# First stage of a fused audio-tower kernel: half of the frequencies, ScalarE normalisation, and last units carried into the second stage

### What does this kernel compute?

```python
h = conv(transpose(x), w_dw, 7 taps, 'SAME', one channel each) + b_dw
h = einsum('od,bds->bos', w_pw, h) + b_pw
h = relu(h)
h = reduce_window(h, max, 2 positions -> 1)          # 256 -> 128
y = real(fft2(transpose(h)))                         # over 128 positions and 192 channels
mu, var = mean(y, -1), var(y, -1)
h = (y - mu) * rsqrt(var + EPS) * gamma + beta
```

### What does the change do?

1. Only the channel frequencies 0 to 96 are made (2 x 97 columns instead of 2 x 192). The second transform makes the frequencies 0 to 95 with cosine and sine, and 96 to 191 by reading the same `Z` backwards with cosine and minus sine.
2. The 64 upper channels of both rows share one pointwise output, one pool and one relu, instead of one for each row.
3. The normalisation goes from VectorE to ScalarE (scale and bias), with one GpSimd chain for both rows of a unit, on two values a partition: add, negated mean, power, product.
4. ScalarE makes tap 0 ahead of the relu. Each unit's second transform has a bank of its own for both rows.
5. Normalisation and gamma/beta of the last two units run beside the second stage; its row statistics wait for the rows that they read.

```diff
-        wpw = sb("wpw", [128, 3, 256])
-        fd = sb("fd", [128, 2, 2 * C])
-        fs = sb("fs", [128, 2, T])
+        wpw = sb("wpw", [128, 3, 320])
+        fd = sb("fd", [128, 3, 2, C // 2 + 1])
+        fs = sb("fs", [128, 3, T])
...
             def a_pointwise(u):
+                cv0, cv1, w = a["cv0"][u.slot], a["cv1"][u.slot], a["wpw"]
+                full, rest = PS[:, 2 * u.slot, :], PS[:, 2 * u.slot + 1, 0:S]
                 after(pe, "last_tap", u, per=2)
+                after(pe, "pooled", u, back=2, per=2, k=1)
+                mm(full, w[:, 0, 0:128], cv0[:, :, :], True, False)
                 for p in range(2):
-                    bank = PS[:, 2 * u.slot + p, :]
-                    after(pe, "pooled", u, back=2, per=2, k=p + 1)
-                    for m in range(2):
-                        o, k = bank[:, m * S:m * S + S], slice(m * 128, m * 128 + 128)
-                        mm(o, a["wpw"][:, 0, k], a["cv0"][u.slot][:, p, :], True, False)
-                        last = mm(o, a["wpw"][:, 1 + p, k], a["cv1"][u.slot][:, :], False, True)
-                    last.then_inc(s["pointwise"], 1)
+                    last = mm(full[:, p * S:(p + 1) * S], w[:, 1 + p, 0:128], cv1[:, :], False, p == 1)
+                last.then_inc(s["pointwise"], 1)
+                after(pe, "pooled", u, back=2, per=2, k=2)
+                mm(rest, w[:, 0, 192:320], cv0[:, 0, :], True, False)
+                mm(rest, w[:, 0, 128:256], cv0[:, 1, :], False, False)
+                mm(rest, w[:, 1, 192:320], cv1[:, :], False, True).then_inc(s["pointwise"], 1)
...
-                    mm(PS[:, 4 + p, 0:2 * C], h[:, 0, :], a["fd"][:, 0, :], True, False)
-                    mm(PS[:, 4 + p, 0:2 * C], h[:, 1, :], a["fd"][:, 1, :], False, True)\
-                        .then_inc(s["dft_c"], 1)
+                    mm(o, h0[:, p, :], a["fd"][:, 0, :, :], True, False)
+                    mm(o, h1[:, 0, :], a["fd"][:, 1 + p, :, :], False, True).then_inc(s["dft_c"], 1)
...
-                for p in range(2):
-                    after(pe, "z_copied", u, per=2, k=p + 1)
-                    after(pe, "y_normed", u, back=1, per=2, k=p + 1)
-                    mm(PS[:, 6 + p, 0:C], a["fs"][:, 0, :], a["Z"][p][:, 0:C], True, False)
-                    mm(PS[:, 6 + p, 0:C], a["fs"][:, 1, :], a["Z"][p][:, C:2 * C], False, True)\
-                        .then_inc(s["dft_t"], 1)
+                y = PS[:, 6 + u.slot, 0:2 * C].rearrange("p (s c) -> p s c", s=2)
+                low, high = y[:, :, 0:C // 2], y[:, :, C // 2:C]
+                cos, sin, minus_sin = (a["fs"][:, k, :] for k in range(3))
+                up, down = slice(0, C // 2), slice(C // 2, 0, -1)
+                after(pe, "z_copied", u, per=2)
+                after(pe, "y_normed", u, back=2, per=2)
+                mm(low, cos, a["Z"][:, :, 0, up], True, False)
+                mm(low, sin, a["Z"][:, :, 1, up], False, True)
+                mm(high, cos, a["Z"][:, :, 0, down], True, False)
+                mm(high, minus_sin, a["Z"][:, :, 1, down], False, True).then_inc(s["dft_t"], 1)
...
+            def a_norm(u):
+                for p in range(2):
+                    i, rs = 2 * u.slot + p, a["rs"][u.slot]
+                    after(act, "a_nb", u)
+                    after(act, "h_A", u, back=2, per=2, k=p + 1)
+                    act.activation(a["yn"][i][:, :], PS[:, 6 + u.slot, p * C:(p + 1) * C], ACT.Identity,
+                                   bias=rs[:, 3, p:p + 1], scale=rs[:, 1, p:p + 1]).then_inc(s["y_normed"], 1)
...
-            pipelined(act, B // 2, 2, 2, [(a_copy, 3), (a_relu, 2), (fold_made, 2), (a_tap_, 0), (fold_read, 0),
-                                          (a_last_product, 0)])
-            phase_end(act, "act", 1)
+            pipelined(act, B // 2, 2, 2, [(a_copy, 3), (a_mark, 3), (a_tap_, 0), (a_relu, 2), (fold_made, 2), (not_last(a_norm), 4),
+                                          (fold_read, 0), (a_last_product, 0)])
+            phase_end(act, "act", 1, marked=True)
...
+                                     (only(2, lambda: a_norm(sixth)), 0), (only(3, lambda: a_norm(seventh)), 0)], behind=2)
...
             def a_pool(u):
...
+                i = 2 * u.slot
+                for k, width in ((0, 2 * S), (1, S)):
+                    after(dve, "pointwise", u, per=2, k=k + 1)
+                    after(dve, "relu", u, back=2, per=2, k=k + 1)
+                    dve.tensor_reduce(a["hp"][i + k][:, 0:2 - k, :].rearrange("p s t -> p (s t)"),
+                                      PS[:, i + k, 0:width].rearrange("p (t two) -> p t two", two=2), AX.X, ALU.max)\
+                        .then_inc(s["pooled"], 1)
...
-            def a_norm(u):
-                for p in range(2):
-                    i = 2 * u.slot + p
-                    after(dve, "a_rstd", u, per=2, k=p + 1)
-                    after(dve, "h_A", u, back=2, per=2, k=p + 1)
-                    dve.tensor_scalar(a["yn"][i][:, :], PS[:, 6 + p, 0:C], a["mv"][i][:, 0:1], a["rs"][i][:, 1:2],
-                                      ALU.subtract, ALU.mult).then_inc(s["y_normed"], 1)
...
             def b_stats(u):
                 i = u.slot
-                if u.lo == 0:
-                    dve.wait_ge(s["h_A"], 1)
+                if u.lo < 6:
+                    dve.wait_ge(s["h_A"], 2 * u.lo + 2 if u.lo < 5 else B)
...
-            pipelined(dve, B // 2, 2, 2, [(a_stats, 4), (b_first, 4), (a_taps, 1), (a_norm, 4), (a_pool, 2), (a_mark, 2)])
+            pipelined(dve, B // 2, 2, 2, [(a_stats, 4), (b_first, 4), (a_taps, 1), (a_pool, 2), (a_mark, 2)])
...
             def a_rstd(u):
-                for p in range(2):
-                    i = 2 * u.slot + p
-                    after(pool, "a_mv", u, per=2, k=p + 1, nop=True)
-                    rsqrt(a["rs"][i][:, 1:2], a["rs"][i][:, 0:1], a["mv"][i][:, 1:2], EPS, "a_rs", u, 2, p + 1)\
-                        .then_inc(s["a_rstd"], 1)
+                rs = a["rs"][u.slot]
+                mean, var = (a["mv"][u.slot][:, :, k] for k in range(2))
+                after(pool, "y_normed", u, back=2, per=2)
+                after(pool, "a_mv", u, per=2, nop=True)
+                pool.tensor_scalar(rs[:, 0, :], var, EPS, None, ALU.add).then_inc(s["a_rs_a"], 1)
+                pool.tensor_scalar(rs[:, 2, :], mean, -1.0, None, ALU.mult).then_inc(s["a_minus"], 1)
+                after(pool, "a_rs_a", u)
+                pool.tensor_tensor(rs[:, 1, :], rs[:, 0, :], expo[:, 0:1].to_broadcast([128, 2]), ALU.pow)\
+                    .then_inc(s["a_rstd"], 1)
+                after(pool, "a_minus", u)
+                after(pool, "a_rstd", u, nop=True)
+                pool.tensor_tensor(rs[:, 3, :], rs[:, 2, :], rs[:, 1, :], ALU.mult).then_inc(s["a_nb"], 1)
...
-            pipelined(pool, B // 2, 2, 2, [(a_rstd, 4), (a_last_tap, 1), (a_mark, 1), (a_affine, 4), (b_first, 4)])
+            pipelined(pool, B // 2, 2, 2, [(not_last(a_rstd), 4), (a_last_tap, 1), (a_mark, 1), (not_last(a_affine), 4), (b_first, 4)])
...
-            pipelined(pool, B, 2, 2, [(from_second(b_rstd), 0), (only(2, pack_heads), 0), (only(B - 2, lambda: c_rstd(first)), 0),
+            pipelined(pool, B, 2, 6, [(from_second(b_rstd), 0), (only(1, lambda: a_rstd(sixth)), 0),
+                                      (only(2, lambda: a_affine(sixth)), 0), (only(3, lambda: a_rstd(seventh)), 0),
+                                      (only(4, lambda: a_affine(seventh)), 0), (only(5, pack_heads), 0), (only(B - 2, lambda: c_rstd(first)), 0),
```

More of the change, by code:

```diff
@@ L50 @@
     NROW += _w
-RETIRED = ["a_st", "a_mv", "a_rstd", "y_normed", "a_gamma", "z_copied"] + ["b_" + n for n in ("st mv rs_a rstd normed turned zT qk_made qk v_made v scored rowmax max exp p_turned pT "
+RETIRED = ["dft_c", "relu", "a_st", "a_mv", "y_normed", "a_gamma", "z_copied"] + ["b_" + n for n in ("st mv rs_a rstd normed turned zT qk_made qk v_made v scored rowmax max exp p_turned pT "
                               "recip attended added").split()] + \
@@ L312, in audio_tower @@
         st = [sb(f"stA{i}", [128, 6]) for i in range(4)]
-        mv = [sb(f"mvA{i}", [128, 2]) for i in range(4)]
-        rs = [sb(f"rsA{i}", [128, 2]) for i in range(4)]
+        mv = [sb(f"mvA{i}", [128, 2, 2]) for i in range(2)]
+        rs = [sb(f"rsA{i}", [128, 4, 2]) for i in range(2)]
         Bm = dict(wqk=sb("wqk", [128, 2, 256]), wv=sb("wv", [128, 2, C]), **normed_rows("B", 2))
@@ L325, in audio_tower @@
         hT = [sb(f"hT{i}", [128, 2, T]) for i in range(4)]
-        Z = [sb(f"Z{i}", [128, 2 * C]) for i in range(2)]
+        Z = sb("Z", [128, 2, 2, C // 2 + 1])
         A = dict(lt0=lt0, lt1=lt1, x0=x0, x1=x1, wpw=wpw, fd=fd, fs=fs, cv0=cv0, cv1=cv1, hp=hp, hT=hT, Z=Z, yn=yn, st=st, mv=mv, rs=rs)
@@ L466, in only, with not_last @@
             return lambda u: fn() if isinstance(u.v, int) and u.lo == k else None
+        def not_last(fn):
+            return lambda u: fn(u) if u.lo < B // 2 - 2 else None
```

(117 more changed lines are left out.)

### Where does the old version spend its time?

How to read it: one execution, slowest core, us unless ns; L and a number is a source line. 1 busy time by engine, 2 the same in 40 slices (tenths; PEclk the granted TensorE clock), 3 DMA queues, 4 the chain that set the end, 5 groups by cost and what they waited for, 6 DMA issues and landing times. The chain is left out here.

```text
span 711.0 us, 13421 instructions
## 1 busy us (share of the span) xinstructions
PE 636.9 (90%) x4221; PEld 546.2 (77%) x4230; DVE 482.3 (68%) x1261; ACT 379.3 (53%) x1025; POOL 239.7 (34%) x443
## 2 busy tenths in 40 slices
PE   3988869978999988999999999999999999999635
PEld 2666669967787776888999998898789888997422
DVE  7899557757767762233375153766878789968896
ACT  3544234457788785333352235526672657385644
POOL 0388755656887775145400010001100100101111
PEclk9999989989999999999999999999999999999865
DMA  6800022200100100300000000000000000000000
GB/s 215 333 1 0 8 49 44 47 8 16 24 15 14 21 8 17 110 1 1 1 1 1 1 0 1 1 1 0 1 0 1 24 1 1 2 1 24 1 23 22
DMA packets 30607, 18.49 MB, mean 26 GB/s; under 512 B 23834, under 2 KB 28632, under 8 KB 30168
## 3 DMA queue, kind: packets, MB, share of 16 engines
q1 hardware_dynamic: 30552, 17.80, 8.7%
HBM read 16.22 MB, written 1.57 MB: 25 GB/s over the span
## 5 line engine op out<-in xcount | busy, mean ns | idle before, releaser
L580 PE MATMUL PS<-WD,G 128*128 128x192 f32 x960 | 165.2, 327 | 0.0
L580 PE MATMUL PS<-X,WU 128*128 128x512 f32 (+1 forms) x720 | 153.4, 365 | 3.5 <-ACT G L1163 1.4
L580 PEld LDWEIGHTS PS<-WD,G 128*128 128x128 f32 x960 | 155.6, 190 | 0.9
L1163 ACT ACTIVATE G<-PS,cols 128x512 f32<-128x512 f32 (+1 forms) x144 | 88.3, 617 | 113.5 <-PE PS L580 111.9
L580 PEld LDWEIGHTS PS<-X,WU 128*128 128x128 f32 x720 | 120.0, 188 | 28.1 <-ACT G L1163 4.2
L1133 ACT ACTIVATE E<-PS,nmC 128x128 f32<-128x128 f32 x192 | 67.5, 400 | 4.3 <-DVE nmC L1562 4.3
L2142 POOL TENSOR_TENSOR E<-E,rdC 128x512 f32<-128x512 f32 x48 | 49.1, 1041 | 24.2 <-DVE rdC L1575 21.6
L2227 POOL TENSOR_SCALAR rsF<-rsF 128x1 f32<-128x1 f32 x16 | 4.0, 247 | 145.6 <-ACT q2F L1288 145.6
L1343 DVE SCALAR_TENSOR_TENSOR cv<-x,cols,cv 128x512 f32<-128x512 f32 x80 | 44.4, 628 | 8.7 <-ACT cv L1039 8.6
L1133 ACT ACTIVATION_READ_ACCUMULATOR E<-PS,nmC 128x1 f32 x192 | 46.0, 240 | 0.0
L1343 DVE SCALAR_TENSOR_TENSOR H<-PS,comb,H 128x192 f32<-128x192 f32 x64 | 23.7, 410 | 31.9 <-PE PS L580 31.5
(11 more groups left out here) (266 smaller groups left out, 1369.5 us busy)
## 6 DMA issues: line engine op xcount, KB each, us to landing
raw<-in_w_ffn SPq DMA_DIRECT2D x32, 120.0 KB, 2.6
WD<-in_w_ffn SPq DMA_DIRECT2D x1, 2880.0 KB, 16.4
x<-in_x0b SPq DMA_DIRECT2D x1, 1572.0 KB, 6.6
rows<-in_rows SPq DMA_DIRECT2D x1, 1314.0 KB, 11.2
out<-H SPq DMA_DIRECT2D x3, 384.0 KB, 2.6
MIX<-in_w_in SPq DMA_DIRECT2D x1, 1024.0 KB, 5.1
x<-in_x1b SPq DMA_DIRECT2D x1, 786.0 KB, 8.0
x<-in_x0a SPq DMA_DIRECT2D x1, 524.0 KB, 3.5
```

The source lines that it names most:

```text
L580: return nc.tensor.matmul(o, l, r, start=start, stop=stop, **kw)
L1163: act.activation(q["G"][:, m, 0:size * T], up_bank(m)[:, 0:size * T], ACT.Gelu, bias=cols[:, HB + w * HCH + m:HB + w * HCH + m + 1]).then_ ...
```

### How fast was the old version?

| | before |
|---|---|
| time, median of 3 | 712.59 us |
| the profiled execution: its time, its span | 712.9 us, 711.0 us |
| TensorE busy, of the span | 636.9 us, 90% |
| VectorE busy | 482.3 us, 68% |
| ScalarE busy | 379.3 us, 53% |
| GpSimd busy | 239.7 us, 34% |
| mean granted TensorE clock | 0.965 |
| VectorE busy from 50 to 60 us, in the first stage | 9.33 us of 10 |
| TensorE busy from 50 to 60 us | 8.55 us of 10 |
| GpSimd busy from 50 to 60 us | 8.23 us of 10 |

### What was predicted before the run?

VectorE was taken to set the first stage's pace, with GpSimd next, holding the unit at about 8.4 us. From 712.6 us, 6 us for the loop and 5 us for the boundary gave 701.6, say 702 us, range 695 to 708.

### What happened to the run time?

New time over old: 0.9919, so faster.

The kernel after takes 706.63 us (median of 4 runs, 705.63 to 707.58) against 712.56 us before: ratio 0.9919, 95% interval 0.9907 to 0.9931. It is 5.9 us faster; 10.6 us had been forecast. The profiled execution took 706.43 us, with a span of 704.6 us.

What follows compares the result with a forecast made beforehand.

Steps and rivals of the forecast that it cites:

- 8.4 us was forecast: Steady first stage: a unit falls from 9.28 to about 8.4 us, as GpSimd then needs about 8.3 us.
- 0.65 + 0.85 + 0.35: VectorE's savings per first-stage unit: wait for tap 0, normalisation, merged pools; VectorE alone would come to about 7.4 us.
- GpSimd's own two terms: GpSimd in each unit: gamma/beta operations beside the taps cost 1.5 us more; the merged deviation chain gives back about 1 us.
- The forecast's terms: VectorE in each unit: 0.65 us of waiting for tap 0 goes, and 0.85 us of normalisation.
- The merged pools: VectorE in each first-stage unit: merging the pools gives an estimated 0.35 us more.
- About 7 units: First-stage loop: 0.9 us saved in each of about 7 units, 6 us in all.
- TensorE's fewer columns are off the path: First stage: VectorE sets the pace, so fewer TensorE columns were given no gain.
- The boundary: Between the stages: about 4 us of waiting and 2 us of half-clock work go, about 1 us delay comes; net 5 us.
- half clock in the loop: First-stage loop: TensorE, idle over 2 us per unit, falls to half clock; unit over 12 us, about 730 us; slower 0.07.

### Why was the prediction right in direction and too large in size?

The prediction was 702 us, 10.6 us less; the kernel took 706.6 us, 5.9 us less, inside the range of 695 to 708. The main cause of the gain: a unit of the first stage takes 8.36 us instead of 9.28 in the steady loop, the last units leave the pipeline 2.3 us sooner, and the second stage's row 1 follows row 0 after 3.1 us instead of 6.7. The main reason that it isn't more: the steady loop is less than half of the stage (33.9 us of 82), VectorE's taps became 1.0 us slower in every unit, and the work moved into the second stage took back 2.6 us.

- **The unit: 8.4 us was forecast, 8.36 us measured.** The forecast took VectorE to be free at about 7.4 us and GpSimd to be what holds the unit, because its products run slower beside VectorE's taps. The slowing is real, but it shows on VectorE: the profile has VectorE busy 9.99 us of 10, and ten tap operations that took 5.71 us now take 6.70. Everything else in VectorE's unit, waits included, went from 3.57 to 1.66 us, 1.9 us less as forecast (0.65 + 0.85 + 0.35); the 1.0 us of slower taps, which the forecast left at nothing for VectorE, brings it to 8.36 us. With gamma and beta left out but for one column the taps took 5.35 us, the unit went to 7.01 us and the kernel to 696.7 us. So the limiting engine was named wrongly, and that the number was right is partly luck: the two engines get in each other's way, and the wait is hidden in VectorE's busy time. By the Trainium skill, page "SBUF — State Buffer", section "Who interferes with whom", a VectorE instruction with two SBUF inputs contends with a GpSimd instruction that reads SBUF; the taps have two such inputs, and the trace agrees, with 6.70 against 5.35 us. GpSimd's own two terms were both too large and cancelled: its four gamma/beta operations took 3.20 us instead of 2.88, 0.3 us more and not 1.5, and the merged chain 2.46 us instead of 2.72, 0.3 us less and not 1.
- **What shortened the unit.** With tap 0 put back behind the relu the unit was 8.97 us, with the normalisation put back on VectorE 8.87 us: 0.61 and 0.51 us. The forecast's terms were 0.65 and 0.85 us. The second is smaller because the taps then come earlier and lie beside all four of GpSimd's products instead of three: 0.77 us left VectorE's list and 0.26 us came back in its taps. In the kernel's time the move to ScalarE couldn't be seen at all: without it the kernel took 706.07 us. The merged pools, forecast at 0.35 us, weren't undone alone; in VectorE's list they went from 1.32 to 0.94 us.
- **"About 7 units" was the step that failed most, 6 us forecast for the loop.** Only the four intervals between tap 6 of unit 3 and that of unit 7 run at the steady pace; they gave 3.3 us. The first three are held by the fill, and there 1.3 us was lost in the profiled execution: the relu of unit 0 stood behind a tap that waited 3.29 us for `x` from memory, TensorE went idle, and its granted clock was 0.83 over 20 to 30 us. With that one relu moved ahead, tap 6 of unit 3 started 2.6 us earlier, 1.6 of it clock. The clock's part isn't there in every execution: with only the last units' work put back into the first stage, so with the same steps in the fill, TensorE was idle 0.96 us ahead of its first transform instead of 1.90, the clock stayed at 1.00, and row 0 started at 80.44 us, 5.9 us sooner than before the change. The forecast's 6 us were near that by another route, since 3.3 us of it are loop and 2.3 us drain.
- **"TensorE's fewer columns are off the path" was wrong outside the loop.** With all frequencies made again the steady unit stayed at 8.36 us, but the kernel took 709.57 us, 2.9 us more: in the traces, against an execution whose clock also stayed at 1.00 in the fill, 2.1 us up to tap 6 of the fifth unit and 1.8 us in the drain, where one engine waits for the other and each transform, with ScalarE's copy of it, stands on the path. The forecast had no term for the drain; it gained 2.3 us.
- **The boundary.** The forecast: 4 us of waiting and 2 us of half-clock work go, 1 us of delay comes, 5 us net. Measured: 3.6 us of waiting went, as forecast. The half-clock work stayed, only earlier: the clock was 0.50 over 89 to 91 us, after a stretch in which TensorE was busy 0.71 us of 2. The delay was 2.6 us, not 1: rows 3 and 4 and rows 4 and 5 are 4.0 and 3.5 us apart instead of 2.8 and 2.7, with GpSimd and ScalarE doing the last units' work between, and VectorE once waiting 0.61 us for a row that GpSimd had to finish first. Net 1.0 us against the kernel before. Put back into the first stage, the same work cost 4.9 us in the trace, since ScalarE now had to finish it before row 0 could go on; the medians differ by 1.3 us, within the scatter.
- **The way in which it could have ended slower was half clock in the loop, about 730 us.** The clock did fall there (0.84 and 0.83 in two of the 10 us windows after 40 us, 1.00 before the change), but the unit stayed near 8.36 us. In the unit whose work ran mostly at a granted clock of 0.50, the first transform and the pointwise product took 2.89 and 3.59 us instead of 1.58 and 3.18, 1.7 us more, and TensorE had been idle 2.46 us ahead of them: the loop had room for it.

### What carries over to other kernels?

Work taken off a full engine moves the rest of its list in time: look what it now runs beside, above all VectorE operations with two SBUF inputs against GpSimd's. A busy share of 100% can contain waiting; the mean time of one operation before and after tells. Count the steady iterations between marks before a gain per iteration is multiplied, and price fill and drain by themselves, since an engine with slack in the loop can be the path there.

### What did the runs show of the hardware?

- Ten taps on VectorE took 5.35 us beside GpSimd operations on one column, 5.71 before, 6.44 and 6.70 with more and more of GpSimd's 192-column products beside them; each product beside the taps cost one tap 0.33 to 0.40 us, and a product that took 0.59 us alone took up to 1.04 us there (1.11 before the change). GpSimd operations on two columns or one did not lengthen the taps, but were longer beside them themselves (a power on 128x2: 1.20 us instead of 0.72).
- TensorE's granted clock fell to half without a long gap: in the loop after idle stretches of 2.46 and 2.48 us, and at the boundary after idle stretches of 0.63, 0.93 and 1.07 us in quick succession. With the longer transforms (8.77 us busy of 10) it stayed at 1.00. But with tap 0 put back behind the relu, TensorE was idle 3.05 us ahead of 47.52 us and busy only 6.95 us of the 10 from 40 to 50 us, and the clock stayed at 1.00; after the next idle stretch of 3.06 us it fell to 0.50. So neither the idle stretch nor the busy time alone tells when it falls.
- Where the clock falls in the fill differs from one kernel to the next with the same steps there: tap 6 of unit 3 started at 36.53 us in one execution (TensorE idle 1.90 us ahead of its first transform, clock then 0.50) and at 34.89 and 34.86 us in two others (idle 0.96 and 0.27 us, clock 1.00). What makes these idle stretches differ stays open. The times of the kernel after scatter by 2 us; part of that may be this, which wasn't tested.
